# A post-norm decoder layer: one third of the context transposes moved from TensorE to a DMA transpose

## The diff under test

In contexts 2 to 7, blocks 8 to 11 (the last third) of the high and the low half are transposed by two DMA transposes on the sync engine's queue, issued in the third step (j = 2) of the batch before. PE and ACT keep the first two pieces. The first score of a batch now waits for the DMA as well as for the second piece's copy, and the counts of all waits on the copies go from three to two for each context.

```diff
+PE_PIECES = NB - 1
 ...
     if c % 2:
-        at = {2: (0, 7), 3: (1, 7), 6: (2, 6)}
+        at = {2: (0, 7), 3: (1, 7)}
     else:
-        at = {4: (0, 6), 5: (1, 6), 6: (2, 6)}
+        at = {4: (0, 6), 5: (1, 6)}
 ...
+            def transpose_rest(c):
+
+                blocks = slice(TB * PE_PIECES, KT)
+                sp.wait_ge(ctx_split, NB * (c + 1))
+                sp.wait_ge(scored, QT * (c - 1))
+                for hl in range(2):
+                    sp.dma_start_transpose(cT[:, c % 2, hl, P * TB * PE_PIECES:].rearrange("p (k t) -> p k t", t=P),
+                                           c16[:, c % 4, hl, blocks].rearrange("p k d -> p (k d)")).then_inc(cT_dma[c % 2], 16)
 ...
                 if 1 <= n <= TILES:
                     transpose_high(n - 1)
+                if 2 <= b + 1 < B and j == 2:
+                    transpose_rest(b + 1)
 ...
-                if j == 0 and b < 2:
-                    pe.wait_ge(cT_dma[b], 32)
+                if j == 0:
+                    pe.wait_ge(cT_dma[b % 2], 32 * (b // 2 + 1))
                 if j == 0 and b >= 2:
-                    pe.wait_ge(cT_copied, NB * (b - 1))
+                    pe.wait_ge(cT_copied, PE_PIECES * (b - 1))
 ...
-                elif u == 2 and c % 2:
-                    pe.wait_ge(pair_sum, c - 2)
                 else:
-                    pe.wait_ge(cT_copied, NB * (c - 2) + u)
+                    pe.wait_ge(cT_copied, PE_PIECES * (c - 2) + u)
 ...
-                        pe.wait_ge(cT_copied, NB * (g // 2))
+                        pe.wait_ge(cT_copied, PE_PIECES * (g // 2))
                     if g % 4 == 3 and g // 2 + 2 < B:
-                        pe.wait_ge(cT_copied, NB * (g // 2) + 2)
+                        pe.wait_ge(cT_copied, PE_PIECES * (g // 2 + 1))
 ...
-                    act.wait_ge(cT_trans, NB * (c - 2) + u + 1)
+                    act.wait_ge(cT_trans, PE_PIECES * (c - 2) + u + 1)
```

## The program it belongs to

```python
x = layernorm(x + linear_attention(x))                 # first part, not touched
q = (x @ Wq)                                           # 16 heads of 128
k, v = ctx @ Wk, ctx @ Wv                              # ctx: (8, 1500, 128), 8 key heads for 16 query heads
scores = einsum('bhtd,bhsd->bhts', q, k) / sqrt(128)
attn = softmax(where(mask, scores, -inf))              # over the 1500 context rows
x = layernorm(x + (attn @ v) @ Wo)
x = layernorm(x + routed_experts(x) + shared_expert(x))  # 64 experts, top 6; last part, not touched
```

## Where the time went without the edit

| | before |
|---|---|
| median of 3 runs | 443.34 us (441.7 to 443.5) |
| profiled execution | 442.93 us, span 441.2 us |
| PE busy | 410.9 us (93%) |
| DVE busy | 331.5 us (75%) |
| ACT busy | 273.0 us (62%) |
| queue q1, share of 16 DMA engines | 95.0% |
| chain that ended last | PE 56%, DVE 18%, DMA 10%, SP queue 8%, ACT 4% |

### Profiler output for the unedited kernel

How to read it: one execution, slowest core, us unless ns; L and a number is a source line. 1 busy time by engine, 2 the same in 40 slices (tenths; PEclk the granted TensorE clock), 3 DMA queues, 4 the chain that set the end, 5 groups by cost and what they waited for, 6 DMA issues and landing times.

```text
span 441.2 us, 7481 instructions
## 1 busy us (share of the span) xinstructions
PE 410.9 (93%) x2764; PEld 241.4 (55%) x2764; DVE 331.5 (75%) x640; ACT 273.0 (62%) x357; POOL 66.0 (15%) x92
## 2 busy tenths in 40 slices
PE   7999999798999799999999999999898999999991
PEld 4688644244456354445555456555685566666651
DVE  4598769999979778979979888879768654554334
ACT  4546649879877659869769888858525222233333
POOL 3151810004113004113114001000301000000000
PEclk9999999999999999999999999999999999999998
DMA  8965726999999999999999999989998999999541
GB/s 257 378 165 110 153 77 130 185 188 203 201 203 182 186 180 207 220 196 213 204 213 176 166 204 188 199 130 205 205 270 200 232 258 241 272 257 246 79 50 42
DMA packets 241036, 84.59 MB, mean 192 GB/s; under 512 B 200744, under 2 KB 240488, under 8 KB 240744
## 3 DMA queue, kind: packets, MB, share of 16 engines
q1 hardware_dynamic: 240762, 83.89, 95.0%
q10 hardware_dynamic: 238, 0.23, 0.1%
HBM read 33.83 MB, written 0.46 MB: 78 GB/s over the span
## 4 chain that ended last, share of the span: by engine, by line
PE 56%; DVE 18%; DMA 10%; SPq 8%; ACT 4%; issue 3%; DVEq 0%; ACTq 0%
PE ps L873 10%; DMA ra<-ra 9%; DVE ra L1551 6%; PE ps L1116 6%; PE ps L1075 5%; DVE ra L1526 5%; SPq L435 5%; PE ps L1044 4%; PE ps L885 4%; PE ps L837 3%; PE ps L839 3%; PE ps L838 3%; PE ps L1102 3%; SPq L429 3%; PE ps L805 2%
## 5 line engine op out<-in xcount | busy, mean ns | idle before, releaser
L1551 DVE SCALAR_TENSOR_TENSOR ra<-ra,rr 128x1500 f16<-128x1500 f32 x56 | 99.6, 1778 | 14.2 <-DMA ra<-ra 14.2
L873 PE MATMUL ps<-ra,c 128*128 128x448 f16 x504 | 103.2, 352 | 1.4 <-DMA ra<-ra 0.9
L1526 DVE CUSTOM_DVE_ANT_0 ra<-ps,rb 128x1500 f32<-128x1500 f32 x56 | 96.3, 1719 | 7.9 <-PE ps L839 6.2
L1262 ACT ACTIVATE ra<-ra,rr 128x1500 f16<-128x1500 f32 x56 | 86.1, 1538 | 24.1 <-issue 24.1
L1253 ACT ACTIVATE ra<-ra,nm 128x1500 f32<-128x1500 f32 x56 | 86.5, 1545 | 18.1 <-DVE nm L1526 18.0
L873 PEld LDWEIGHTS ps<-ra,c 128*128 128x128 f16 x504 | 48.3, 98 | 46.4 <-issue 2.8
L837 PE MATMUL ps<-rb,rc 128*128 128x500 f16 x168 | 63.0, 375 | 6.5 <-ACT rb L1233 3.7
L839 PE MATMUL ps<-rb,rc 128*128 128x500 f16 x168 | 62.7, 373 | 0.0
L838 PE MATMUL ps<-rb,rc 128*128 128x500 f16 x168 | 62.7, 373 | 0.0
L546 POOL CAST c<-rb 128x512 f16<-128x512 f32 x24 | 14.7, 611 | 143.2 <-DVE ra L1551 118.3
L837 PEld LDWEIGHTS ps<-rb,rc 128*128 128x128 f16 x168 | 16.3, 97 | 25.6 <-ACT rb L1233 5.4
(11 more groups left out here) (211 smaller groups left out, 548.4 us busy)
## 6 DMA issues: line engine op xcount, KB each, us to landing
ra<-in_L_ffn_w_gate SPq DMA_DIRECT2D x6, 768.0 KB, 5.9
ra<-in_L_ffn_w_up SPq DMA_DIRECT2D x6, 768.0 KB, 8.3
ra<-in_L_ffn_w_down SPq DMA_DIRECT2D x6, 768.0 KB, 10.6
rb<-in_ctx SPq DMA_DIRECT2D x16, 256.0 KB
ra<-in_L_xattn_Wq SPq DMA_DIRECT2D x1, 2048.0 KB, 10.1
ra<-in_L_xattn_Wo SPq DMA_DIRECT2D x1, 2048.0 KB, 17.9
ra<-ra SPq DMA_TRANSPOSE x124, 4.3
rb<-in_ctx SPq DMA_DIRECT2D x8, 192.0 KB
```

The source lines that it names most:

```text
L873: last = nc.tensor.matmul(o, c16[:, (g // 2) % 4, ch, t, :], PT[:, ph, t, cols], start=(t == 0 and ch == 0 and ph == 0), stop=(t == KT - 1 ...
L1262: nc.scalar.activation(PH[:, m % 2, 0:SK], sc[:, m % 3, :], ACT.Copy, scale=rr[:, m % 3:m % 3 + 1]).then_inc(p_high, 1)
L1526: nc.vector.tensor_tensor_reduce(out=sc[:, n % 3, :].rearrange("p (k s) -> p k s", s=KB), in0=ps[:, NB * (n % 2):NB * (n % 2 + 1), 0:KB], ...
L1551: nc.vector.scalar_tensor_tensor(PL[:, m % 2, 0:SK], sc[:, m % 3, :], rr[:, m % 3:m % 3 + 1], PH[:, m % 2, 0:SK], ALU.mult, ALU.subtract). ...
```

## A guess before measuring

The prediction took PE as nearest to its limit, with the DMA engines also close to the bound. A gain of 6.4 us minus 3.6 us of delays gave about 2.8 us, so 440.5 us, range 436.5 to 446.5 us.

## Timing with the edit

Slower: a run takes 3.1% more time than it did.

The kernel after took 457.34 us against 443.24 us before: a ratio of 1.0313 (95% interval 1.0289 to 1.0336), 14.1 us slower. The profiled execution has a span of 453.4 us against 441.2 us.

A forecast was written before the change was run, and what follows sets the result against it.

The forecast's parts named there:

- PE is nearest to its limit, so nearly all that is taken from it is won: Attention stage: removing 2.7 us of PE transposes and 3.7 us of copy waits gains at most 6.4 us, nearly all on the path.
- The queue waited for 27.9 us between 100 and 300 us, so it has the room: Sync engine's queue: some 4 us of waiting in a batch leaves room, on average, for the new DMA transposes.
- The estimate of 0.6 to 1.25 us for a new issue: Sync queue: each new DMA transpose, a third of a P transpose in size, takes this long; 1.2 to 2.5 us per batch.
- A delayed low transpose lets 0.6 us a batch reach PE, 3.6 us in all: Each batch: a burst of up to 2.5 us delays one or two P transposes for DVE; 0.6 us of that reaches PE.
- The new transposes were never waited for themselves: Next batch's scores: the new transposes have four steps before first use, so they should cause no waits of their own.
- The other side: Saturated DMA engines: 5% more transpose traffic stretches four context-loading batches by 1.5 us each, ending near 447 us; slower by over 0.5%: 0.24.

## Review

### Why the prediction was wrong

The forecast was a gain of 2.8 us, to 440.5 us, with a range up to 446.5 us; the kernel took 457.34 us, 14.1 us slower than before. Below the cause, the steps of the prediction are given in bold, in short.

**The cause.** Two DMA transposes were added per context, twelve in all, on a DMA issue queue of the sync engine that was already full: before the change its issues followed each other within about 0.1 us, but for a few gaps of at most 1.1 us, and held it for 28 to 29 of every 30 us between 130 and 250 us. Every DMA transpose in these runs held the queue for at least about 1.2 us however little it moved, and the new ones did so for 1.48 us on average. Twelve times that is 17.8 us of new queue time; 14.1 us reached the end. The rows of one execution of each kernel account for it: from the first to the last transpose of P the queue was held for 226.2 of 249.9 us before and for 242.7 of 261.9 us after, so of 16.5 us more held time 12.0 us lengthened the stage and 4.5 us filled gaps. That it is the number of DMA transposes was shown from both sides: with none added the kernel took 443.03 us, with the same number of blocks in 6 issues 449.79 us, in 12 issues 457.34 us, and with the same bytes in 24 issues 470.71 us, while a quarter of the bytes in 12 issues took 456.70 us. Each issue more or less was worth 1.1 to 1.3 us.

**PE is nearest to its limit, so nearly all that is taken from it is won.** This step failed, and it bears the whole gain. With the PE transposes and the copies taken out and nothing put in their place, the kernel took 443.03 us, against 443.16 us for the kernel before on the same chip. PE's 28.5 to 30 busy us of 30 were no proof of a bound: a queue that is as full beside it paces the same steps. The 3.7 us that PE had waited for the copy and the 2.7 us of transposes became waits for transposes of P: 7.1 us in that kernel, 0.9 us before.

**The queue waited for 27.9 us between 100 and 300 us, so it has the room.** This step failed too, and it hid the loss. The waits view lists 27.9 us, but in the timeline of the same queue the issue rows fill 184.1 of these 200 us, and half of the 15.9 us of gaps come after 270 us. The start of an issue against the end of the work that it waits for settles it: from 98 to 230 us every transpose of a low half of P began 0.06 to 6.0 us after DVE had finished it, so the queue was late and not idle. In the kernel after, the same view lists 30.6 us of waits from 100 to 310 us, with the queue as full. So these waits mostly run while the issue ahead is still being worked off, and they are not room. The estimate of 0.6 to 1.25 us for a new issue, scaled down from its size, was too low: even with one block of 128x128 in each, the median was 1.34 us.

**A delayed low transpose lets 0.6 us a batch reach PE, 3.6 us in all.** The mechanism was right: P transposes land later, DVE waits 26.2 us for them against 14.2 us, and PE then stands. The size was off: 14.1 us, because a full queue has nothing to catch up with. Issuing the pair two steps earlier, away from the context loads, gave 456.73 us, so it was not a burst.

**A term that was not in the sum: the clock.** Three times PE stood still ahead of a weighing job, for 2.76, 4.18 and 4.46 us, and then the granted clock was 0.50 of full for 3 us, which is the lower of its two levels, 1.2 GHz against 2.4 GHz; one run of 12 weighing matmuls took 4.01 us of the chain of the kernel after, where another took 2.27 us. Two such stretches lie on the chain, about 3.5 us of the 14.1 us. The two follow from late transposes of P, and are no second cause. Not every stand brings it: with the pair issued two steps earlier, PE stood for 3.10 and 2.74 us ahead of weighing jobs and the granted clock stayed at 1.00 behind both, and that kernel was no faster. The Trainium skill (TensorE: Matmul & The Clock Gate, Part 1) says that the clock has just two levels and falls to the lower after the array has stood idle; the trace agrees on the levels, with matmuls of 128x448 at 352 ns in most places and up to 581 ns in these stretches.

**What was right.** The new transposes were never waited for themselves: they landed 2.8 us after their issue (median), with four steps to spare, and no score waited for them. The other side, a kernel near 447 us through full DMA engines, had the direction but the wrong resource: with a quarter of the new bytes the time was the same.

**What stays open.** Whether the time belongs to the sync engine or to something behind it that all DMA issues share. With the loop's context loads issued by ACT the kernel took 451.66 us, 5.7 us less than after the change and not the 12 us by which the sync queue's rows were relieved, and the transposes left on that queue grew longer (a P transpose 1.90 us against 1.83 us on average, a new one 1.64 us against 1.48 us). What the extra issues cost ACT's own work was not measured apart. The Trainium skill (DMA: Bandwidth & Descriptors, Issuing engines are not separate DMA queues) says that DMAs started by the scalar, the sync or the gpsimd engine run on the same 16 DMA engines and that spreading them over issuers saves only the sequencer's time to start them, "which is usually small relative to the DMA itself". The small gain is in keeping with the first half. The second half does not hold here: an issue of a new transpose held the queue for 1.48 us on average, of the 2.8 us (median) to its landing.

### What to carry to other kernels

Before work is moved to DMA, add up the issue rows of the queue that will carry it in the stage in question: if they follow each other without gaps, each further transpose costs most of its issue time, here 1.1 to 1.3 us of the end time whatever it moves. What gave time back here was fewer and larger issues, and in part moving other DMAs to another issuer. A second engine at 95 to 100% busy is no proof that work taken from it is worth anything; take the work out alone, with nothing in its place, and see whether the time moves. Waits listed for a queue are room only where its timeline shows gaps and an issue starts as soon as its data is ready.

### What the runs showed of the hardware that was not expected

- The issue time of an SBUF DMA transpose hardly depends on its size: medians of 1.34 us for one block of 128x128, 1.25 us for two, 1.46 us for four and 1.60 us for eight, and 1.58 to 1.80 us for the twelve blocks of a P tile in the kernels before and after. Issue by issue they vary between 1.2 and 3.8 us.
- Context loads issued on ACT's queue held it for 0.37 to 0.45 us (the large ones), where on the sync queue, between transposes, they held it for about 0.9 us; the transposes on the sync queue became longer instead, by 9.7 us in sum.
- Two stands of PE of 4.18 and 4.46 us that ended with a late transpose were each followed by some 3 us at half clock, so a late DMA was paid for twice; stands of 2.74 and 3.10 us in another run were not, and one of 2.76 us was.
